# Results of 12 of 23 expert blocks by one-hot products, and a shorter routing stage, in a gated cross-attention layer with top-2 experts

## What was changed

- The first 11 blocks are scattered as before. The results of the other 12 are split into a float32r part and its remainder, and each part is multiplied on TensorE with a one-hot matrix that VectorE makes (`whose`: for every row of the block, to which of the 1,024 tokens it belongs). The products of all 12 blocks add up in two PSUM banks, of one batch each; at the end they are copied, transposed and added to the sum of the scattered rows and `x2`. Since a token may lack scattered rows, the result rows in memory are cleared first.
- Each token's two probabilities travel with its row (130 columns instead of 128), and ScalarE scales a block's results with them as it empties PSUM.
- The 23 offsets are loaded into TensorE's registers by one call.
- The choice of experts, the residual and the ranks are done for four tiles or for all at a time, where they were done for two tiles or one batch. The attention gate is folded into `v_ext`, and ScalarE does that step, the layer norm's last step and the probabilities. The row of place numbers is fp16.
- `SPLIT_FROM = BLOCKS` means that the up-projection of every block stays one plain fp32 product; the split code behind that switch isn't run.

```diff
+F32R = mybir.dt.float32r
...
-        place = sb("place", [P, P])
...
+        place = sb("place", [P, P], F16)
...
+SCATTERED = 11
+SPLIT_FROM = BLOCKS
+ROW = D + 2
...
+        ps_h, ps_acc, ps_fin = K[0:2], K[6:8], K[0:4]
+
+        def ps_xs(q):
+            return K[2 + q % 4][:, 0:P]
+
+        def ps_hid(q):
+            return K[2 + q % 4][:, P:P + HID]
+
+        def ps_y(q):
+            return K[2 + q % 4][:, P + HID:P + HID + D]
...
+            sp.wait_ge(s_clear, 1)
+            sp.dma_start(choice_rows, ys[:]).then_inc(s_cleared, 16)
             for b in range(B):
                 sp.wait_ge(s_xn, T * (b + 1))
+                sp.wait_ge(s_p, 2 * (b + 1))
                 sp.dma_start(token_rows[:, b * T:(b + 1) * T], x2_n[:, b * T:(b + 1) * T]).then_inc(s_rows[b], 16)
-            sp.wait_ge(s_done, 16 * BLOCKS)
+            sp.wait_ge(s_cleared, 16)
...
+            pool.iota(token_col[:], pattern=[[1, TILES], [TILES, P]], base=1, channel_multiplier=0,
+                      allow_small_or_imprecise_dtypes=True).then_inc(s_const, 1)
+            pool.memset(ys[:], 0.0).then_inc(s_clear, 1)
...
+            pool.wait_ge(s_cleared, 16)
+            for q in range(SCATTERED):
                 pool.wait_ge(s_y, q + 1)
...
+            act.wait_ge(s_vps, 1)
+            act.wait_ge(s_gates, 1)
+            act.activation(v_ext[:], ps_v[0:J, 0:B * DX].rearrange("p (b n) -> p b n", n=DX), ACT.Copy,
+                           scale=gates[0:J, 0:1]).then_inc(s_v, 1)
...
+            def normalise(b):
+                act.wait_ge(s_shift, b + 1)
+                for t in range(b * T, (b + 1) * T):
+                    act.activation(x2_n[:, t, 0:D], x2[:, t], ACT.Identity, bias=shift_n[:, t:t + 1],
+                                   scale=rstd[:, TILES + t:TILES + t + 1]).then_inc(s_xn, 1)
+
+            def probabilities(b):
+                of = slice(b * T, (b + 1) * T)
+                act.wait_ge(s_gap, b + 1)
+                act.activation(half_tanh[:, of], gap[:, of], ACT.Tanh, scale=0.5).then_inc(s_tanh, 1)
+                act.wait_ge(s_half, 2)
+                act.wait_ge(s_tanh, b + 1)
+                for r in range(2):
+                    act.activation(x2_n[:, of, D + r], half_tanh[:, of], ACT.Identity, bias=half_gate[:, 0:1],
+                                   scale=half_gate[:, r:r + 1]).then_inc(s_p, 1)
+
...
+            def results(q):
+                act.wait_ge(s_yps, q + 1)
+                act.wait_ge(s_ps, q + 1)
+                if q >= SCATTERED + 2:
+                    act.wait_ge(s_acc, q - SCATTERED - 1)
+                act.activation(y[:, q] if q < SCATTERED else y_hi[:, q % 2], ps_y(q), ACT.Copy,
+                               scale=p_slot[:, q:q + 1]).then_inc(s_y, 1)
...
+            for b in range(B):
+                act.wait_ge(s_all, b + 1)
+                act.activation(acc_col[:, b], ps_acc[b][:], ACT.Copy).then_inc(s_accc, 1)
...
+            def choose(b):
+                of = slice(b * T, (b + 1) * T)
+                dve.wait_ge(s_exp, (b + 1) * T)
+                chain(dve.reciprocal(e_inv[:, of], e_sum[:, of]))
+                for k in (2 * b, 2 * b + 1):
+                    dve.wait_ge(s_o, k + 1)
+                    dve.wait_ge(s_xg, k + 1)
+                    for t in (2 * k, 2 * k + 1):
+                        made = note(dve.scalar_tensor_tensor(out=sc[:, t], in0=pair(ps_o[k], t % 2, DX)[:, D:DX],
+                                                             scalar=e_inv[:, t:t + 1], in1=xg[:, t], op0=ALU.mult,
+                                                             op1=ALU.add))
+                for i in range(T):
+                    dve.wait_ge(s_chain, made - T + 1 + i)
+                    most = note(dve.max(best[:, b * T + i], sc[:, b * T + i]))
+                for i in range(T):
+                    dve.wait_ge(s_chain, most - T + 1 + i)
+                    note(dve.max_index(which[:, b * T + i], best[:, b * T + i], sc[:, b * T + i]))
                 all_noted()
+                n = CHOICES // B
+                dve.tensor_tensor(hot[:, b * n:(b + 1) * n].rearrange("p (i r) e -> p i r e", r=2), number[:],
+                                  which[:, of, 0:2].unsqueeze(3).broadcast_to([P, T, 2, E]), ALU.is_equal).then_inc(s_hot, 1)
+
+            def residuals(b):
+                for t in range(b * T, (b + 1) * T):
+                    note(dve.scalar_tensor_tensor(out=x2[:, t], in0=pair(ps_o[t // 2], t % 2, DX)[:, 0:D],
+                                                  scalar=e_inv[:, t:t + 1], in1=x_in[:, t], op0=ALU.mult, op1=ALU.add))
+
+            def shifts(b):
+                of, of2 = slice(b * T, (b + 1) * T), slice(TILES + b * T, TILES + (b + 1) * T)
+                dve.wait_ge(s_rstd, B + b + 1)
+                dve.scalar_tensor_tensor(out=shift_n[:, of], in0=moments[:, of2, 0], scalar=-1.0, in1=rstd[:, of2],
+                                         op0=ALU.mult, op1=ALU.mult).then_inc(s_shift, 1)
+
+            def ranks():
+
+                n = CHOICES // B
+                for b in range(B):
+                    of = slice(b * n, (b + 1) * n)
+                    dve.wait_ge(s_rank, b + 1)
+                    note(dve.tensor_tensor(hot_rank[:, of], ps_rank[b][:, 0:n * E].rearrange("p (g e) -> p g e", e=E),
+                                           hot[:, of], ALU.mult))
                 all_noted()
+                chain(dve.tensor_reduce(rank[:], hot_rank[:], AX.X, ALU.add))
+                chain(dve.tensor_scalar(blk_raw[:], rank[:], 1.0 / P, -0.496, ALU.mult, ALU.add))
+                chain(dve.tensor_scalar(blk[:], blk_raw[:], ROUND, -ROUND, ALU.add, ALU.add))
+                note(dve.scalar_tensor_tensor(out=slot[:], in0=blk[:], scalar=-float(P), in1=rank[:], op0=ALU.mult,
+                                              op1=ALU.add))
...
+            def places():
+
+                note(dve.tensor_scalar(second[:], row_no[:], 1, None, ALU.bitwise_and))
+                dve.wait_ge(s_at, 1)
+                note(dve.tensor_copy(row_f[:], row_at[:]))
+                all_noted()
+                chain(dve.tensor_copy(is_second[:], second[:]))
...
             choose(0)
-            choose(1)
             residuals(0)
-            residuals(1)
             second_stats(0)
             variances(2)
-            choose(2)
-            choose(3)
-            residuals(2)
-            residuals(3)
+            choose(1)
+            residuals(1)
             second_stats(1)
+            shifts(0)
             variances(3)
-            normalise(0)
-            ranks(0)
-            ranks(1)
+            ranks()
             block_starts()
-            slots(0)
-            slots(1)
-            normalise(1)
+            slots()
+            shifts(1)
+            row_numbers()
             block_experts()
-            row_numbers()
+            places()
+
...
+            def block_probabilities(q):
+                dve.wait_ge(s_xs[q], 16)
+                chain(dve.tensor_tensor(p_gap[:, q:q + 1], xs[:, q, D + 1:D + 2], xs[:, q, D:D + 1], ALU.subtract))
+                dve.scalar_tensor_tensor(out=p_slot[:, q:q + 1], in0=p_gap[:, q:q + 1], scalar=is_second[:, q:q + 1],
+                                         in1=xs[:, q, D:D + 1], op0=ALU.mult, op1=ALU.add).then_inc(s_ps, 1)
...
-            def results(q):
-                dve.wait_ge(s_yps, q + 1)
-                dve.tensor_copy(y[:, q], ps_y[q % 2][:, 0:D]).then_inc(s_y, 1)
-
+            def whose_rows(q):
+
+                if q >= SCATTERED + 2:
+                    dve.wait_ge(s_acc, q - SCATTERED - 1)
+                dve.tensor_scalar(whose[:, q % 2], token_col[:], row_f[:, q:q + 1], None, ALU.is_equal).then_inc(s_whose, 1)
+
+            def results_low(q):
+                dve.wait_ge(s_y, q + 1)
+                dve.scalar_tensor_tensor(out=y_lo[:, q % 2], in0=ps_y(q), scalar=p_slot[:, q:q + 1],
+                                         in1=y_hi[:, q % 2].bitcast(F32), op0=ALU.mult, op1=ALU.subtract).then_inc(s_ylo, 1)
+
...
             for q in range(BLOCKS):
...
                 hidden(q)
-                if q == 1:
-                    gaps()
-                if q == 5:
-                    probabilities()
-                if q >= 2:
-                    results(q - 2)
-            results(BLOCKS - 2)
-            results(BLOCKS - 1)
-
+                block_probabilities(q)
...
+                if q - 1 >= SCATTERED:
+                    whose_rows(q - 1)
+                if q - 2 >= SCATTERED:
+                    results_low(q - 2)
+            results_low(BLOCKS - 2)
+            whose_rows(BLOCKS - 1)
+            results_low(BLOCKS - 1)
+
+            for b in range(B):
+                of = slice(b * T, (b + 1) * T)
+                dve.wait_ge(s_ys[b], 16)
+                two = ys[:, 2 * b * T:2 * (b + 1) * T].rearrange("p (t r) d -> p t r d", r=2)
```

(190 more changed lines are left out.)

106 lines of the change are left out of this document (40 added, 66 removed).

## The computation

```python
def xattn(q_in, k_v, Wq, bq, Wk, bk, Wv, bv):          # x: (2, 512, 128), k_v: (2, 77, 128)
    q, k, v = q_in @ Wq + bq, k_v @ Wk + bk, k_v @ Wv + bv
    sim = jnp.einsum('bid,bjd->bij', q, k) * 128 ** -0.5
    return jnp.einsum('bij,bjd->bid', jax.nn.softmax(sim, axis=-1), v)

def ffn(x, w12, w3, gate_w):                           # 8 experts, hidden width 256, top 2
    scores = jnp.einsum('btd,ed->bte', x, gate_w)
    topk_scores, topk_idx = jax.lax.top_k(scores, 2)
    topk_probs = jax.nn.softmax(topk_scores, axis=-1)
    total_probs = jnp.sum(jax.nn.one_hot(topk_idx, 8) * topk_probs[..., None], axis=-2)
    h12 = jnp.einsum('btd,ehd->bteh', x, w12)
    hidden = jax.nn.silu(h12[..., :256]) * h12[..., 256:]
    expert_out = jnp.einsum('bteh,edh->bted', hidden, w3)
    return jnp.sum(total_probs[..., None] * expert_out, axis=-2)

x = x + jnp.tanh(g_xattn[0]) * xattn(layernorm(x), ctx_1024, Wq, bq, Wk, bk, Wv, bv)
x = x + jnp.tanh(g_ffn[0]) * ffn(layernorm(x), w12, w3, gate_w)
```

## The kernel as it stood

| what | before |
|---|---|
| median time of 3 runs | 107.94 us (107.31 to 108.12) |
| time of the profiled execution | 107.5 us |
| its span | 105.8 us |
| TensorE matmul busy (PE) | 67.0 us, 63% |
| VectorE busy (DVE) | 48.0 us, 45% |
| ScalarE busy (ACT) | 31.5 us, 30% |
| GpSimd busy (POOL) | 51.7 us, 49% |
| gathers, 23 | 955 ns each on GpSimd |
| scatters, 23 | 970 ns each on GpSimd |
| reload of the results, 2 | 4.3 us from issue to landing |

### One profiled run, no edit

How to read it: one execution, slowest core, us unless ns; L and a number is a source line. 1 busy time by engine, 2 the same in 40 slices (tenths; PEclk the granted TensorE clock), 3 DMA queues, 4 the chain that set the end, 5 groups by cost and what they waited for, 6 DMA issues and landing times.

```text
span 105.8 us, 1482 instructions
## 1 busy us (share of the span) xinstructions
PE 67.0 (63%) x352; PEld 41.3 (39%) x352; DVE 48.0 (45%) x224; ACT 31.5 (30%) x106; POOL 51.7 (49%) x70
## 2 busy tenths in 40 slices
PE   5997889840279800002999999999999999400000
PEld 2496663310133200001446676766766766300000
DVE  1488999998999000000032453424424334200491
ACT  3377870000000000000245565655656644100000
POOL 6462003030000377777777777777777777740000
PEclk9999976996555555555559999999999999955555
DMA  2779930002001112112133213311111111113722
GB/s 57 275 239 409 423 128 0 0 0 99 0 0 44 55 48 51 50 50 50 50 50 65 65 57 36 65 50 50 50 56 50 65 59 50 50 50 102 294 99 99
DMA packets 3929, 9.22 MB, mean 87 GB/s; under 512 B 1009, under 2 KB 1906, under 8 KB 3922
## 3 DMA queue, kind: packets, MB, share of 16 engines
q1 hardware_dynamic: 2162, 5.83, 15.0%
q0 software_dynamic: 1472, 3.02, 10.5%
q10 hardware_dynamic: 288, 0.29, 0.9%
HBM read 6.58 MB, written 2.56 MB: 86 GB/s over the span
## 4 chain that ended last, share of the span: by engine, by line
PE 41%; DVE 25%; DMA 14%; issue 13%; POOL 2%; SPq 1%; ACT 1%; POOLq 0%; DVEq 0%
PE bank L716 21%; PE bank L734 9%; PE bank L724 5%; DVE slot_hot L454 4%; DMA ys<-done_scr 4%; DMA x_in<-x 3%; PE bank L710 3%; DMA xs<-rows_scr,row_at 3%; DMA done_scr<-y,done_at 2%; DVE y_one L567 2%; DVE x_n L434 2%; DVE x L428 2%; DMA rows_scr<-x_n 2%; POOL done_scr L267 2%; PE bank L589 2%
## 5 line engine op out<-in xcount | busy, mean ns | idle before, releaser
L261 POOL DMA_INDIRECT xs<-rows_scr,row_at x23 | 22.0, 955 | 19.0 <-DMA rows_scr<-x_n 12.3
L546 DVE TENSOR_TENSOR hid<-silu,bank 128x256 f32<-128x256 f32 x23 | 9.7, 421 | 40.6 <-ACT silu L338 40.6
L716 PE MATMUL bank<-w_all,xs_col 128*128 x46 | 25.7, 642 | 0.2 <-ACT xs_col L332 0.2
L267 POOL DMA_INDIRECT done_scr<-y,done_at x23 | 22.3, 970 | 7.0 <-issue 5.2
L332 ACT ACTIVATE xs_col<-bank 128x128 f32<-128x128 f32 x23 | 6.3, 277 | 36.6 <-PE bank L710 34.5
L710 PE MATMUL bank<-ident,xs 128*128 128x128 f32 x23 | 6.7, 300 | 12.9 <-issue 12.9
L734 PE MATMUL bank<-w_all,hid_col 128*128 x92 | 14.2, 278 | 0.7 <-ACT hid_col L344 0.7
L338 ACT ACTIVATE silu<-bank 128x256 f32<-128x256 f32 x23 | 8.8, 384 | 16.0 <-PE bank L716 16.0
L578 PE MATMUL bank<-zeros_h 128*128 128x512 f16 x34 | 12.6, 527 | 1.2 <-DVE zeros_h L374 1.2
L734 PEld LDWEIGHTS bank<-w_all,hid_col 128*128 128x128 f32 x92 | 12.1, 192 | 1.1 <-issue 1.1
L246 POOL TENSOR_TENSOR rstd<-var_eps,minus_half 128x4 f32<-128x4 f32 x4 | 4.1, 1032 | 15.4 <-DVE var_eps L392 15.4
(11 more groups left out here) (108 smaller groups left out, 71.0 us busy)
## 6 DMA issues: line engine op xcount, KB each, us to landing
w_all<-weights SPq DMA_DIRECT2D x4, 768.0 KB, 6.7
ys<-done_scr SPq DMA_DIRECT2D x2, 512.0 KB, 4.3
x_in<-x SPq DMA_DIRECT2D x2, 256.0 KB, 3.4
rows_scr<-x_n SPq DMA_DIRECT2D x2, 256.0 KB, 2.0
out<-y_out SPq DMA_DIRECT2D x4, 128.0 KB, 1.7
xs<-rows_scr,row_at POOLq DMA_INDIRECT x23, 2.7
done_scr<-y,done_at POOLq DMA_INDIRECT x23, 2.2
par_a<-params_a ACTq DMA_DIRECT2D x1, 142.0 KB, 3.3
```

The source lines that it names most:

```text
L261: pool.indirect_dma_start(out=xs[:, q], out_offset=None, in_=rows_scr, in_offset=bass.IndirectOffsetOnAxis(ap=row_at[:, q:q + 1], axis=0)) ...
L267: pool.indirect_dma_start(out=done_scr, in_=y[:, q], in_offset=None, out_offset=bass.IndirectOffsetOnAxis(ap=done_at[:, q:q + 1], axis=0)) ...
L546: dve.tensor_tensor(hid[:, q % 2], silu[:, q % 2], ps_h[q % 2][:, HID:2 * HID], ALU.mult).then_inc(s_hid, 1)
L716: pe.matmul(ps_h[q % 2][:], xs_col[:, q % 2], w_flat[:, bass.ds(at[q], 2 * HID)], start=True, stop=True).then_inc(s_h, 1)
```

## On the chip

Slower: a run takes 12.0% more time than it did.

The changed kernel takes 121.0 us (median of 4 runs, 119.98 to 121.44) where the kernel before takes 108.03 us (107.31 to 108.16): 1.120 times the time (95% interval 1.113 to 1.127), slower by 13 us. The prediction was 97.0 us, with a range of 92.5 to 102.

The account below looks back on a forecast made before the run. The prediction took TensorE's late loop start and its work per block as the bounds: 105.8 - 14 (start) + 11 (products) + 1 (friction) - 8 (tail) gives 95.8 us of span, 97.0 us measured, range 92.5 to 102.

Parts of the forecast that it names:

- the overlap of the loop: Block loop: bound by TensorE; VectorE's work of some 2.4 us per block comes close to TensorE's 2.5.
- 12 x 0.9 is 11 us more on TensorE: One-hot blocks: four 512-column float32r products in each of 12 blocks, at fp16 speed, add 11 us on TensorE.
- I add 1 us for friction: Block loop: 1 us added because VectorE's work per block comes close to TensorE's.
- the prediction's sum: Whole kernel: 105.8 - 14 + 11 + 1 - 8 gives 95.8 us of span, and 97 us measured.
- The slower case named: One-hot products: float32r at plain fp32 pace costs 41 us instead of 11, time about 127 us; slower had chance 0.07.
- The comparison on VectorE: One-hot blocks: comparing 1,024 columns per block on VectorE, estimated at 1.2 us.
- The start: Before the loop: gathers begin near 32.5 us and the loop near 35.7, 14 us earlier.
- the one register load: TensorE before the loop: one load under 4 us lets the loop start when first rows land, 10.7 us earlier.
- The tail: After the last product: copy, transposes, sum and store take about 6 us instead of 14.

## Afterwards

### Why the prediction was wrong, and what held

**The main cause.** The changed kernel is slower because one PSUM bank holds the input rows, the hidden rows and the result of a block, so that TensorE's transpose of a new block's rows waits until the result of the block four before has been read: 6.0 us in all for ScalarE's copy of the result and 10.0 us for VectorE's remainder of it, and about 0.4 us a block in the start behind each wait (the transpose and the up-projection took 1.36 us together instead of 0.97). The pitch of a scattered block rose from 1.64 to 2.56 us, that of a one-hot block from the 2.57 of its work to 4.14. With the loop's four banks given out by kind instead (one for rows, one for hidden rows, two in turns for results), the order and all the work kept and only the waits moved with the banks, the changed kernel took 97.8 us (median of 4) instead of 121.0: all 23 us that were missing. With the banks shared and only that transpose set behind the up-projection it took 104.1 us (one run).

**The step that failed: the overlap of the loop, "12 x 0.9 is 11 us more on TensorE" and "I add 1 us for friction".** The prediction took the loop as bound by TensorE's work on both sides and changed only the work; it checked that VectorE's work for a block stays under TensorE's, and left 1 us for all waits. It never priced the new waits, though the changed kernel writes them down: the transpose's wait turned from "the copy of the rows two blocks ago" into "the result of four blocks ago". Four blocks ago sounds far, but the loop is skewed: the down-projection of that block stands last in the iteration just before, with only the one-hot products behind it. The loop took 77.2 us (36.7 to 113.9) where the prediction's sum had 54, the 42 of the kernel before and 12 more.

**The slower case named was not the one that came.** It was float32r at the pace of plain fp32. One float32r product of 512 columns took 0.23 us from its start to the next one's, 0.93 for a block's four, so 12 x 0.93 = 11.2 us: the term was right.

**The comparison on VectorE was over-priced, and it didn't matter.** The estimate was 1.2 us for 1,024 columns; it took 0.75. With the banks by kind VectorE was busy 16.5 of 24 us.

**The start came as forecast.** The gathers began at 33.8 us (forecast near 32.5) and the loop at 36.7 (35.7), where the kernel before began it at 49.6. There TensorE had stood idle for 12.9 us while it loaded 23 registers, a mean of 12.9 / 23 = 0.56 us each. The Trainium skill, "DMA: Bandwidth & Descriptors", section "Latency and other measured facts", puts the floor of a `tensor_load` at about 600 ns; the mean of 0.56 us in the trace lies close to it, a little below.

**But one step of the reasoning stood on the wrong bound.** The prediction gave the one register load 10.7 us of its own. Put alone into the kernel before, it moved TensorE's last product by 10 us and the time by nothing (0.998 times, 0.995 to 1.001), since GpSimd's 46 indirect DMAs, 1.25 and 1.27 us apart, reached to 94 us anyway. With 12 scatters taken away and the banks by kind, GpSimd's last scatter was done at 76.5 us, 13 us ahead of TensorE's last product, so there its queue no longer set the end and the earlier start could count. In the sum the two stood together, so the number was not hurt.

**The tail came as forecast.** From TensorE's last one-hot product to the end of the span it took 5.4 us (113.9 to 119.3), where the forecast had about 6 and the kernel before 14.

**Without the bank waits the sum holds, part by part.** With the banks by kind and all else of the change in place, the kernel took 97.8 us, where the prediction said 97.0. In its profiled execution the loop started at 36.0 us (forecast 35.7) and lasted 53.4 (54), and the tail took 5.3 (about 6); so the nearness does not come from errors that cancel.

**Why a wait has to cover the whole bank** isn't shown by any run here. The Trainium skill, "PSUM — Partial Sum Buffer", section "PSUM bank collisions raise a hardware error", says that two engines may not access one bank at the same time in the same 32 partitions, whatever the addresses, and that semaphores have to guard by bank and such partitions, or simply by bank. In the changed kernel the sums of the one-hot products took two of the six banks in which the loop had its rows, hidden rows and results, so these had to fit in four and to share. One bank for each block, guarded as a whole, obeys the rule, and so does one bank for each kind; the runs show that they differ by 23 us. No run here puts two engines on one bank at once.

### What to carry to other kernels

When buffers of a software-pipelined loop are merged, write down for each first writer which reader it now waits for, and where that reader's producer stands in the order of the iteration: a ring of four is no slack when the producer is the last instruction before. Give a scarce PSUM bank to one kind of short-lived value rather than to all stages of one block, so that each wait is for something that was done long ago. And where an engine gets to a stage earlier, look for a second queue that ends at the same time before the gain is counted.

### What the runs showed of the hardware

- A float32r product with 512 columns took 0.23 us from start to start at the full clock; the two records of a plain fp32 up-projection of 512 columns took 0.86 us together. So the split into two float32r products costs about half as much as one fp32 product.
- The compare of 1,024 fp32 columns took 0.75 us and 128 columns with fp16 output 0.26 us before: eight times the columns took about three times as long. The two differ in their output type and in their scalars too, so this is not a rate.
- With an fp16 row of place numbers the 16 slot matrices took 3.66 us instead of 4.18, or 0.23 us each instead of 0.26: the narrower input saved about an eighth of their time.
